# GpSimd's picking matrix behind the layer norm, its later constants behind the router, and the router's copy behind the norm

## The edit

GpSimd waits for all eight tiles of the norm before it makes `pick`, and for `split_kept` (VectorE has copied the turned weights of the router) before it makes the constants of the next block. VectorE copies the turned router after the norm's last tile and no longer ahead of it.

```diff
@@ GpSimd of moe_ffn_0
             nc.gpsimd.memset(split[:, :, :], 0.0).then_inc(pool_made, 1)
             nc.gpsimd.memset(weight[:, :, :], 1.0).then_inc(pool_made, 1)
+            pool.wait_ge(xn_ready, ST)
             link(nc.gpsimd.memset(pick[:, :, :], 0.0))
             for part in range(PARTS):
                 made = nc.gpsimd.affine_select(out=pick[:, :, :], in_=pick[:, :, :],
...
             made.then_inc(pool_made, 1)
+            pool.wait_ge(split_kept, 1)
             g["prefetched"].constants(nc, g)
@@ VectorE of moe_ffn_0
             layer_norm_stats(nc, link, x, stats, mv, rstd, ST, var_ready)
+            dve.wait_ge(std_ready, 1)
+            layer_norm_apply(nc, link, xn, x, mv, rstd, ST, xn_ready)
             dve.wait_ge(router_turned, 1)
             nc.vector.tensor_copy(routerT[:, :], ps[2][:, 0:E]).then_inc(router_kept, 1)
-            dve.wait_ge(std_ready, 1)
-            layer_norm_apply(nc, link, xn, x, mv, rstd, ST, xn_ready)
             for j in range(2):
                 dve.wait_ge(xn_turned, j + 1)
```

## The computation

```python
x = x + xattn0(layernorm(x), ctx, ctx, mask)
xn = layernorm(x)                                  # the block of this change
scores = sigmoid(xn @ gate_w.T)                    # 16 experts
inds = top_k(scores + expert_bias, 8)
combine = scores at inds, divided by their sum, * 2.826, else 0
y = sum over e of combine[:, e] * ((silu(xn @ w_gate[e].T) * (xn @ w_up[e].T)) @ w_down[e].T)
y = y + (silu(xn @ shared_gate.T) * (xn @ shared_up.T)) @ shared_down.T
x = x + y
x = x + xattn1(layernorm(x), ctx, ctx)
x = x + ffn_by_argmax(layernorm(x))
```

## Where the time went without the edit

| what | value |
|---|---|
| median of 3 runs | 1554.79 us (1553.84 to 1558.14) |
| the profiled execution's own time | 1555.71 us |
| its span | 1553.9 us |
| busy over the span: PE, DVE, ACT, POOL | 92%, 80%, 69%, 5% |
| expert block, from its first to its last instruction | 272.4 to 401.0 us |
| granted clock of TensorE, 274.0 to 296.3 us | 0.50 |
| granted clock of TensorE, 300 to 400 us | 1.00 |
| TensorE busy, 278.0 to 286.6 us | 0.00 of 8.60 us |
| TensorE busy, 300 to 400 us | 97.9 of 100 us |

### One profiled run, no edit

The page is one execution under the profiler, slowest core; times in us unless marked ns, Lnnn a source line. Parts: engine busy times, 40 slices in busy tenths (PEclk is TensorE's granted clock), DMA queues, the critical chain, the costliest instruction groups (busy, mean ns, idle before and its releaser), DMA issues. The chain is left out here.

```text
span 1553.9 us, 31556 instructions
## 1 busy us (share of the span) xinstructions
PE 1421.9 (92%) x12549; PEld 611.4 (39%) x12549; DVE 1236.6 (80%) x1683; ACT 1074.0 (69%) x1888; POOL 80.9 (5%) x158
## 2 busy tenths in 40 slices
PE   7999999599756689999999999999999999999956
PEld 3667768344544422222222222322222222223224
DVE  5666565644657699999999999999999999998035
ACT  1312111222445459999999999999999999999931
POOL 0000000300122400000000000000000000000010
PEclk9999999699989979999999999999999999999976
DMA  7822400011000010000000000000000000000000
GB/s 243 281 85 89 165 0 1 27 35 47 26 22 24 0 21 1 2 2 1 1 2 1 1 1 2 1 1 1 1 2 1 2 1 2 2 2 1 2 1 14
DMA packets 31740, 43.51 MB, mean 28 GB/s; under 512 B 4469, under 2 KB 27834, under 8 KB 30714
## 3 DMA queue, kind: packets, MB, share of 16 engines
q1 hardware_dynamic: 31610, 41.69, 8.0%
HBM read 41.16 MB, written 0.52 MB: 27 GB/s over the span
## 5 line engine op out<-in xcount | busy, mean ns | idle before, releaser
L1616 ACT ACTIVATE x_probs<-banks 128x512 f32<-128x512 f32 (+1 forms) x1632 | 876.3, 630 | 30.1 <-PE banks L1517 24.6
L1658 DVE TENSOR_REDUCE x_cmax<-banks 128x2 f32<-128x986 f32 x780 | 859.4, 1176 | 11.4 <-PE banks L1532 9.9
L1550 PE MATMUL banks<-x_probs,v_nat 128*9 128x256 f32 x6464 | 511.4, 383 | 2.9 <-ACT x_probs L1616 0.9
L1517 PE MATMUL banks<-x_qb,kT 64*128 64x512 bf16 (+1 forms) x1632 | 323.9, 379 | 3.7 <-ACT x_probs L1616 3.7
L1532 PE MATMUL banks<-kT,x_qa 64*128 64x493 bf16 x1560 | 300.5, 382 | 6.0 <-DVE x_cmax L1658 5.3
L1532 PEld LDWEIGHTS banks<-kT,x_qa 64*128 64x128 bf16 x1560 | 75.1, 93 | 338.5 <-DVE x_cmax L1658 264.3
L1517 PEld LDWEIGHTS banks<-x_qb,kT 64*128 64x128 bf16 (+1 forms) x1632 | 144.1, 94 | 99.9 <-ACT x_probs L1616 45.2
L1550 PEld LDWEIGHTS banks<-x_probs,v_nat 128*9 128x9 f32 x6464 | 96.9, 88 | 206.5 <-issue 180.1
L496 ACT ACTIVATE a_pr<-a_ms,a_nmax 128x6404 f32<-128x6404 f32 x8 | 45.1, 5643 | 148.4 <-DVE a_nmax L393 148.4
L420 DVE COPY a_pT<-banks 128x512 f32<-128x512 f32 (+1 forms) x104 | 69.0, 670 | 57.7 <-PE banks L305 57.7
L326 PE MATMUL banks<-a_pT,a_ctx 128*128 128x128 f32 (+1 forms) x816 | 109.7, 278 | 4.7 <-DVE a_pT L420 4.7
(11 more groups left out here) (235 smaller groups left out, 924.9 us busy)
## 6 DMA issues: line engine op xcount, KB each, us to landing
a_ms<-in_fside_1xSxS_dram SPq DMA_DIRECT2D x6, 3202.0 KB, 10.4
a_ms<-in_fside_1xSxS_dram SPq DMA_DIRECT2D x10, 512.0 KB, 4.4
a_chunk<-in_ctx_dram SPq DMA_DIRECT2D x12, 256.0 KB, 3.6
p_chunk<-in_ctx_dram SPq DMA_DIRECT2D x12, 256.0 KB, 2.8
a_ms<-in_fside_1xSxS_dram SPq DMA_DIRECT2D x1, 1154.0 KB, 7.9
m_w<-in_L_ffn_w_gate_dram SPq DMA_DIRECT2D x16, 64.0 KB, 1.8
m_w<-in_L_ffn_w_up_dram SPq DMA_DIRECT2D x16, 64.0 KB, 1.9
m_w<-in_L_ffn_w_down_dram SPq DMA_DIRECT2D x16, 64.0 KB, 1.9
```

The source lines that it names most:

```text
L1517: pe.matmul(bank[0:rows, :], kT[half, pair_of(u), kt * P:kt * P + rows], qb[half, u % 2, :], start=True, stop=True).then_inc(ring_ready, 1)
L1550: mm = pe.matmul(ps[ACC][at:at + HD + 1, first:first + n], vn[0:rows, kt, 2 * pair_of(u) + h, :], probs[0:rows, (u * KT + kt) % PB, h, fir ...
L1616: nc.scalar.activation(probs[0:rows, tile % PB, h, :], bank_of(item)[0:rows, :], ACT.Exp).then_inc(ring_done, 1)
L1658: nc.vector.tensor_reduce(cmax[:, u % 2, job // PIECES, job % PIECES, :], big[:, M_BANK + 2 * (n % 2):M_BANK + 2 * (n % 2) + 2, 0:PN], AX_ ...
```

## Measured

The edit hardly moved the run time (-0.47%).

| | before | after |
|---|---|---|
| median, us (6 runs each) | 1556.47 | 1548.70 |
| ratio of the times | | 0.9953, 95% interval 0.9936 to 0.9970 |
| profiled execution: its own time, span | 1555.71, 1553.9 us | 1552.19, 1550.4 us |
| expert block in the profile | 129.10 us | 121.88 us |

The kernel became faster by 0.47%, which is 7.3 us of 1556.47; the interval leaves 4.7 to 10.0 us. The medians are 7.8 us apart.

The account below looks back on a forecast made before the run. One chain at the expert block's head (norm, turning, logits, router, then loop) sets the end. Turning 8.7 us earlier, of which 7.0 us are left: 1554.8 - 7.0 = 1547.8 us, range 1545.0 to 1550.6 us.

Parts of the forecast that it names:

- turning 8.7 us earlier: Expert block's head: with GpSimd out of the norm and no router wait, TensorE starts turning at 277.96, not 286.67 us.
- The returned part: Router: sum of sigmoid and bias, due at 284.7 us, is held until GpSimd's `pick` ends, taking back 1.7 us.
- VectorE kept from SBUF while GpSimd works there: Norm at the expert block's head: GpSimd's work beside it accounts for 7 us between 9.13 and 2.14 us.
- The later constants: GpSimd's constants for the next block run beside the loop, whose VectorE operations read PSUM: nothing gained or lost.
- The rival that would have made it slower: Loop: TensorE's clock rises later, first 20 us at half clock, costing some 10 us, 1557.8 us; chance of slower 0.03.

## Looking back

### Why the prediction was right, and where it was not

**The cause of the gain.** In the kernel before, the norm's eight `tensor_scalar` ran beside long GpSimd operations, three selects of 2.12 us and three memsets of 1.0 to 1.9 us, and six of the eight were held until one of these ended: 9.13 us for work of 2.14 us. With VectorE's order changed alone, the kernel took 1556.07 us against 1555.76 us before, and the expert block 129.09 us against 129.10 us. With GpSimd's waits alone, the norm took 2.13 us and the block 123.98 us. With the same selects cut into pieces of 128 columns, and no wait, the norm took 2.14 us and the block 124.55 us. So the main cause is long GpSimd instructions beside the norm: the gain came where they were moved away and where they were cut short, and not where only VectorE's order changed. The Trainium skill, "SBUF — State Buffer", "Who interferes with whom", has GpSimd share a pair of SBUF ports with VectorE in its two-port modes, which it says `tensor_scalar` can enter; one instruction holds the pair to its end, while the other side fully blocks. The traces agree as far as they show it, with `tensor_scalar` of 0.34 us each that took up to 2.50 us; no row shows the mode itself.

**The size of the gain.** The prediction's sum was: turning 8.7 us earlier, less 1.7 us that GpSimd's moved work takes back by holding the sum of sigmoid and bias, 7.0 us in all, with that sum's end at 286.6 to 286.8 us. It ended at 286.68 us, the block became 7.22 us shorter, and the median was 1548.70 us where 1547.8 us was forecast. The forecast counted down from 1554.8 us, the median of three runs of the kernel before; six runs gave 1556.47 us, so the medians lie 7.8 us apart. The returned part was then taken out by itself: without the selects that sum took 0.29 instead of 2.03 us and the block 1.53 us less. The prediction had put 1.7 us on it; without the selects TensorE no longer idled before it turned the split weights, where it had idled for 1.29 us, and its own work set the end.

**The step that failed** was the general reading behind the sum: "VectorE kept from SBUF while GpSimd works there". It is too wide in two ways. A `tensor_tensor` with two SBUF inputs took its usual 0.29 us beside a memset (with the constants made directly behind `pick`), and 2.03 us beside a long select, which reads SBUF. And beside selects of 128 columns, 0.29 us each, neither the norm (2.14 us) nor that sum (0.29 us) was slowed at all. The number came out, in part by luck, because the operation beside the router's sum happened to be a long select. The same section of the Trainium skill says that two SBUF inputs contend with a GpSimd instruction that reads SBUF and not with one that only writes it; the 0.29 us beside the memset and the 2.03 us beside the long select agree.

**What the prediction left unsplit.** It gave the 8.7 us as one term for GpSimd out of the norm and no wait for the router. VectorE's new order, the norm ahead of the router's copy, is worth nothing alone (0.0 us) and 2.1 us once GpSimd is away, because the norm's end is set by the later of two things: GpSimd's last operation (286.5 us) and the router's DMA plus the norm (279.5 us).

**The later constants**, the three memsets for the next block, were to run beside the loop and count for nothing. They cost nothing there: VectorE's operations at the loop's head, which read PSUM, take 0.68 and 0.69 us beside them, as they do without them. But GpSimd's wait ahead of them brings 0.39 us: with the constants made directly behind `pick` one `tensor_scalar` of the router was held (0.55 instead of 0.17 us), and the block took 122.27 us instead of 121.88 us.

**The rival that would have made it slower**, a clock that rises late and leaves the loop at half speed, didn't come. The granted clock rose to full speed at about 289.1 us instead of 296.4 us, 11.1 us after TensorE began to turn the norm's tiles (9.7 us before the change), and stayed there for the next 100 us.

### What to carry to other kernels

When a short VectorE operation of SBUF operands takes several times its usual time, look for a GpSimd instruction whose end is that operation's end, and move that instruction off the critical chain or cut it into short ones: in this kernel 51 short selects, though twice as long in sum, slowed neither the norm nor the sum of sigmoid and bias. (Short selects together with the whole change were not run. An estimate from these rows: begun at 277.84 us, `pick` would take 1.9 + 13.2 us and be ready at about 293 us, when the loop first reads it (293.28 us in the changed kernel), so little would be left to gain.) Reordering the victim gains nothing while the blocker stays; move the blocker first, and then ask where its new place puts it beside single-input or two-input steps between SBUF tiles. Operations that read PSUM kept their time beside it here, a copy of 128x512 its 0.69 us beside a long select; only a copy that came behind a held `tensor_scalar` ended as late as that one.

### What the runs showed of the hardware that was not expected

- A memset of GpSimd holds a `tensor_scalar` of only 8 columns (0.17 us alone; 0.58 us in the kernel before, 0.55 us with the constants made directly behind `pick`, 2.57 us with the selects in short pieces) but not a `tensor_tensor` of 128 columns (0.29 us). A `reciprocal` of 8 columns was held neither beside a long select (0.19 us) nor beside a memset (0.20 us).
- Three memsets in a row let that `tensor_scalar` in only after the last: it was issued at 289.70 us, the memsets changed over at about 289.9 and 291.2 us, and it ended at 292.27 us. Selects of 0.29 us in a row let `tensor_scalar` through without any delay. What makes the difference, whether the changeover or the short time in which a small select touches SBUF, wasn't tried.
- In the last block TensorE's clock stayed at half speed to the end in the profiled execution of the changed kernel (0.50) and came back for a stretch in those of the kernel before and of the kernel with GpSimd's waits alone (0.70 over their last 14 and 17 us). The first took 2.8 us longer than the kernel before from the last block's norm on. What decides it was not tried.
